# Attention's values and gates of two neighbouring chunks by seven block products in place of eight

### Which function is being tuned?

```python
xn = _layernorm(x)                      # (8, 2048, 1024)
x = x + attn(xn) + ffn(xn)

# attention: 4 heads, key width 256, value width 512 per head
q = split(x @ Wq, dk) * dk ** (-0.5)
k = split(x @ Wk, dk)
v = split(x @ Wv, dv)
gk = log_sigmoid(x @ Wgk1 @ Wgk2 + bgk2) / 16        # R = 16
# scan over tokens, per head
S = S * exp(g_t)[:, None] + k_t[:, None] * v_t[None, :];  o_t = q_t @ S
g = (x @ Wg).reshape(b, n, h, dv)
o = o * rsqrt(mean(o * o, -1) + EPS) * g_norm_weight
o = o * (g * sigmoid(g))
attn = o.reshape(b, n, h * dv) @ Wo

# ffn, width 4096
h = relu(x @ w1 + b1);  ffn = h @ w2 + b2
```

### Which lines change?

For a pair of neighbouring chunks, values and gates together are a 2 x 2 block product: rows the two chunks, columns Wv and Wg of the head, depth cut in two halves of 512. It is now made of seven products of 12 matmuls for each of the two pairs of a unit in place of eight half-depth blocks (four products of 24). For it the second phase forms the sums of the weights (seven pieces for four) on GpSimd and stores them split; the sums of x, which the first phase makes already, are stored too, and the rows are paired as neighbours instead of four apart. In attention a ring of three buffers takes the weight pieces and a ring of two the sums of x. In each slot the products of both pairs follow each other, one in each of the two banks. Product 3 is accumulated on 5, and 6, 7 and 4 on 1, in PSUM; after 5, 3 and 2 ScalarE copies the bank to SBUF, after 1, 6 and 7 VectorE adds the bank to such a copy. Slots 4 to 9 hold two products (24 matmuls), slots 10 and 11 one each (12). The four silus stand in slots 7 to 10 in place of 5, 7, 9 and 11. In the second phase the preparation of weights takes 64 jobs over units 8 to 61 in place of 40.

```diff
-    for (mn, w) in (("wq", 2048), ("wk", 2048), ("wv", 4096), ("wg", 4096), ("wo", 4096)):
+    for (mn, w) in (("wq", 2048), ("wk", 2048), ("wo", 4096)):
         WD[mn] = (dscr(f"{mn}_hi", [4, 128, w]), dscr(f"{mn}_lo", [4, 128, w]))
+
+    wvg_d = (dscr("wvg_hi", [4, 128, 7, 2048]), dscr("wvg_lo", [4, 128, 7, 2048]))
+
+    xt_d = dscr("xt_d", [2, 4, 128, 2, JC, 4 * C])
...
+    Wr = [put(kb, f"w_vg{i}", [128, 2, 4, 512], BF16) for i, kb in enumerate((36, 44, 126))]
+    Tr = [put(kb, f"a_xt{i}", [128, 2, 2, 4, C], BF16) for i, kb in enumerate((112, 116))]
...
+    rows_of = lambda n: (8 * bunits[n][1] + 2 * bunits[n][2], 8 * bunits[n][1] + 2 * bunits[n][2] + 1)
...
-    jobs = [(mn, h, q) for h in range(4) for mn in ("wq", "wk", "wv", "wg", "wo")
-            for q in range(2 if mn in ("wq", "wk") else 4)]
...
+    qko = [(mn, h, q) for h in range(4) for mn in ("wq", "wk", "wo") for q in range(4 if mn == "wo" else 2)]
+    VG_ORDER = (4, 5, 1, 7, 6, 2, 3)
+    VG_BUF = {4: 0, 5: 0, 7: 1, 1: 2, 6: 2, 2: 3, 3: 3}
+    jobs = qko + [("wvg", h, kk, i) for h in range(4) for kk in range(2) for i in VG_ORDER]
...
+    upto = lambda n: 0 if n < 8 else (n - 8) * NL // 10 if n < 18 else min(NP, NL + (n - 18) * (NP - NL) // 44)
+    jobs_at = {n: range(NA + upto(n), NA + upto(n + 1)) for n in range(NB)}
...
+    P_SEQ = (5, 3, 2, 1, 6, 7, 4)
+    T_SEQ = (5, 6, 7, 4)
+    P_AT = {4: ((5, 0), (5, 1)), 5: ((3, 0), (3, 1)), 6: ((2, 0), (2, 1)), 7: ((1, 0), (1, 1)),
+            8: ((6, 0), (6, 1)), 9: ((7, 0), (7, 1)), 10: ((4, 0),), 11: ((4, 1),)}
+
+    SILU_AT = {7: 0, 8: 2, 9: 1, 10: 3}
+    SILU_NO = {0: 0, 2: 1, 1: 2, 3: 3}
+    silu_no = lambda ui, j: JC * ui + SILU_NO[j]
...
-        for j in range(JC):
-            names += [("wv", j), ("wg", j)]
+        names += [("p", i, jj) for i in P_SEQ for jj in range(2)]
...
-        def p_vg(ui, mn, j):
-            n = fill_no[ui, mn, j]
+        def p_op(ui, i, jj):
+            n = fill_no[ui, "p", i, jj]
+
             free_bank(n)
-            wh, wl = wsb[mn + "h"], wsb[mn + "l"]
-            for k in range(8):
-                if k % 4 == 0:
-                    te.wait_ge(s_wvgo[mn, k // 4], 32 * (ui + 1))
-                te.matmul(fbank(n)[:], xah[:, j, k, :], wh[:, k, :], start=(k == 0), stop=False)
-                te.matmul(fbank(n)[:], xah[:, j, k, :], wl[:, k, :], start=False, stop=False)
-                last = te.matmul(fbank(n)[:], xal[:, j, k, :], wh[:, k, :],
-                                 start=False, stop=(k == 7))
+            m = 7 * ui + P_SEQ.index(i)
+            te.wait_ge(s_wop[m % 3], 32 * (m // 3 + 1))
+            W = Wr[m % 3]
+            if i in T_SEQ:
+                r = 4 * ui + T_SEQ.index(i)
+                te.wait_ge(s_xt[r % 2], 16 * (r // 2 + 1))
+                xh, xl = Tr[r % 2][:, 0, jj], Tr[r % 2][:, 1, jj]
+            else:
+                j, k0 = {1: (2 * jj, 0), 2: (2 * jj, 4), 3: (2 * jj + 1, 4)}[i]
+                xh, xl = xah[:, j, k0:k0 + 4, :], xal[:, j, k0:k0 + 4, :]
+            for k in range(4):
+                te.matmul(fbank(n)[:], xh[:, k, :], W[:, 0, k, :], start=(i in (5, 2, 1) and k == 0),
+                          stop=False, skip_group_check=True)
+                te.matmul(fbank(n)[:], xh[:, k, :], W[:, 1, k, :], start=False, stop=False,
+                          skip_group_check=True)
+                last = te.matmul(fbank(n)[:], xl[:, k, :], W[:, 0, k, :], start=False, stop=(k == 3),
+                                 skip_group_check=True)
             last.then_inc(s_fill, 1)
...
-        def v_lo(ui, j):
-            n = fill_no[ui, "wv", j]
-            v.wait_ge(s_vhi, ui * JC + j + 1)
-            v.scalar_tensor_tensor(out=vs[ui % 2][j][:, 1, :], in0=fbank(n)[:], scalar=1.0,
-                                   in1=vs[ui % 2][j][:, 0, :], op0=ALU.mult,
-                                   op1=ALU.subtract).then_inc(s_fdve, 1)
+        def p_add(ui, i, jj):
+
+            n = fill_no[ui, "p", i, jj]
+            dst = {1: gs[ui % 2][2 * jj], 6: gs[ui % 2][2 * jj + 1], 7: vt[ui % 2][jj]}[i]
+            v.wait_ge(s_fill, n)
+            v.wait_ge(s_fact, fill_act[fill_no[ui, "p", {1: 2, 6: 3, 7: 5}[i], jj]])
+            v.tensor_tensor(out=dst[:], in0=fbank(n)[:], in1=dst[:], op=ALU.add).then_inc(s_fdve, 1)
+
+        def v_lo_second(ui, jj):
+            dst = vs[ui % 2][2 * jj + 1]
+            v.wait_ge(s_vhi, JC * ui + jj + 1)
+            v.wait_ge(s_fdve, fill_dve[fill_no[ui, "p", 7, jj]])
+            v.tensor_tensor(out=dst[:, 1, :], in0=vt[ui % 2][jj][:], in1=dst[:, 0, :],
+                            op=ALU.subtract).then_inc(s_vl2, 1)
+
+        def v_lo_first(ui, jj):
+            n = fill_no[ui, "p", 4, jj]
+            dst = vs[ui % 2][2 * jj]
+            v.wait_ge(s_vhi, JC * ui + 2 + jj + 1)
+            v.scalar_tensor_tensor(out=dst[:, 1, :], in0=fbank(n)[:], scalar=1.0, in1=dst[:, 0, :],
+                                   op0=ALU.mult, op1=ALU.subtract).then_inc(s_fdve, 1)
...
-            elif i >= 4 and i % 2 == 0:
-                v_lo(ui, (i - 4) // 2)
-            elif i >= 4:
-                silu(ui, (i - 4) // 2)
+            elif i in (7, 8, 9):
+                for op, jj in P_AT[i]:
+                    p_add(ui, op, jj)
+                if i == 9:
+                    for jj in range(2):
+                        v_lo_second(ui, jj)
+            elif i > 9:
+                v_lo_first(ui, i - 10)
+            if i in SILU_AT:
+                silu(ui, SILU_AT[i])
...
-        def v_hi(ui, j):
-            n = fill_no[ui, "wv", j]
-            sc.wait_ge(s_fill, n)
+        def v_free(ui, j):
+
             if ui > 1:
                 sc.wait_ge(s_kv, 2 * ((ui - 2) * JC + j + 1))
             elif ui == 0:
                 sc.wait_ge(s_ys[Y_PAIR[5 + j // 2]], 32)
             elif j in (1, 2):
                 sc.wait_ge(s_ys[Y_PAIR[4]], 32)
-            act(vs[ui % 2][j][:, 0, :], fbank(n)[:], AF.Copy).then_inc(s_vhi, 1)
+
+        def p_copy(ui, i, jj):
+
+            n = fill_no[ui, "p", i, jj]
+            sc.wait_ge(s_fill, n)
+            if i == 5:
+                v_free(ui, 2 * jj)
+                dst = vt[ui % 2][jj]
+            else:
+                j = 2 * jj + (i == 3)
+                if ui > 1:
+                    sc.wait_ge(s_og, (ui - 2) * JC + j + 1)
+                elif ui == 0:
+                    sc.wait_ge(s_ys[Y_PAIR[7 + j // 2]], 32)
+                dst = gs[ui % 2][j]
+            act(dst[:], fbank(n)[:], AF.Copy).then_inc(s_fact, 1)
+
+        def v_hi_second(ui, jj):
+            v_free(ui, 2 * jj + 1)
+            sc.wait_ge(s_fdve, fill_dve[fill_no[ui, "p", 7, jj]])
+            act(vs[ui % 2][2 * jj + 1][:, 0, :], vt[ui % 2][jj][:], AF.Copy).then_inc(s_vhi, 1)
+
+        def v_hi_first(ui, jj):
+            n = fill_no[ui, "p", 4, jj]
+            sc.wait_ge(s_fill, n)
+            sc.wait_ge(s_vl2, 2 * ui + jj + 1)
+            act(vs[ui % 2][2 * jj][:, 0, :], fbank(n)[:], AF.Copy).then_inc(s_vhi, 1)
 
         def silu(ui, j):
-            n = fill_no[ui, "wg", j]
-            m = ui * JC + j
-            e, gt = es[j % 2], gs[ui % 2][j]
-            sc.wait_ge(s_fill, n)
-            if ui > 1:
-                sc.wait_ge(s_og, (ui - 2) * JC + j + 1)
-            elif ui == 0:
-                sc.wait_ge(s_ys[Y_PAIR[7 + j // 2]], 32)
-            act(gt[:], fbank(n)[:], AF.Copy).then_inc(s_fact, 1)
-            sc.wait_ge(s_fact, fill_act[n])
+            m = silu_no(ui, j)
+            e, gt = es[m % 2], gs[ui % 2][j]
+            sc.wait_ge(s_fdve, fill_dve[fill_no[ui, "p", (1, 6)[j % 2], j // 2]])
             if m > 1:
                 sc.wait_ge(s_sig4, m - 1)
             act(e[:], gt[:], AF.Exp, scale=-1.0).then_inc(s_sig1, 1)
...
-            elif i % 2 == 0:
-                v_hi(ui, (i - 4) // 2)
-            else:
-                silu(ui, (i - 4) // 2)
+            elif i < 7:
+                for op, jj in P_AT[i]:
+                    p_copy(ui, op, jj)
+            elif i == 9:
+                for jj in range(2):
+                    v_hi_second(ui, jj)
+            elif i > 9:
+                v_hi_first(ui, i - 10)
+            if i in SILU_AT:
+                silu(ui, SILU_AT[i])
...
+        def store_xt(m):
+            p, i, z = m // 8, m // 2 % 4, m % 2
+            gp.dma_start(out=xt_d[p, i, :, z].rearrange("p j n -> p (j n)"),
+                         in_=XC[p][:, T_SEQ[i] - 1, z].rearrange("p j a c -> p (j a c)")
+                         ).then_inc(s_xs[p], 16)
...
+        def after_piece(k):
+
+            F0, F1, F2, F3 = pl_in
+            if k < len(qko):
+                if k + 4 < len(qko):
+                    prep_load(k + 4)
+                else:
+                    vg_load(0, in_buf(k))
+                return
+            G, i = (k - len(qko)) // 7, jobs[k][3]
+            more = G + 1 < 8
+            if i == 4:
+                gp.wait_ge(s_plfb[1], 16 * (NL // 4 + G + 1))
```

(138 more changed lines are left out.)

74 lines of the change are left out of this document (40 added, 34 removed).

### Where does the old version spend its time?

One profiled execution on the slowest core, in us unless ns is written; L12 is line 12 of the kernel. 1 busy time (PEld: TensorE's weight loads), 2 busy tenths in 40 slices (PEclk: granted clock), 3 DMA queues, 4 the chain that ended last, 5 costly groups with the idle time before them and its releaser, 6 DMA issues.

```text
span 3082.2 us, 43912 instructions; the slowest of 8 cores (3031.8 to 3082.2 us)
## 1 busy us (share of the span) xinstructions
PE 2881.9 (94%) x13376; PEld 1338.7 (43%) x13376; DVE 1591.6 (52%) x2260; ACT 952.2 (31%) x2064; POOL 1021.6 (33%) x1245
## 2 busy tenths in 40 slices
PE   3699999988999999999999999999999999999997
PEld 2344444433344444444444444444444444444443
DVE  7677676766656566643443433343344434434443
ACT  5445455543211212102222322222232223222322
POOL 5534444433664445210222122222122222222222
PEclk8899999999889999999999999999999999999999
DMA  5347776658788888474033314312341333143201
GB/s 155 116 153 177 176 181 182 181 154 240 204 198 209 200 237 229 149 221 142 15 110 110 103 56 144 109 37 95 117 126 44 105 112 103 53 144 110 66 18 55
DMA packets 157682, 411.03 MB, mean 133 GB/s; under 512 B 13216, under 2 KB 64416, under 8 KB 153360
## 3 DMA queue, kind: packets, MB, share of 16 engines
q1 hardware_dynamic: 129936, 312.53, 32.6%
q0 software_dynamic: 27520, 95.71, 14.6%
HBM read 292.64 MB, written 115.34 MB: 132 GB/s over the span
## 4 chain that ended last, share of the span: by engine, by line
PE 74%; DMA 6%; DVE 6%; issue 5%; ACT 4%; POOL 3%; DVEq 0%; SPq 0%; ACTq 0%; POOLq 0%
PE pb L486 6%; PE pb L484 6%; PE pb L485 6%; PE pb L419 6%; PE pb L422 6%; PE pb L421 6%; PE pb L473 4%; PE pb L471 4%; PE pb L472 4%; PE pb L513 4%; PE pb L515 3%; PE pb L514 3%; PE pb L381 3%; PE pb L384 3%; PE pb L386 3%
## 5 line engine op out<-in xcount | busy, mean ns | idle before, releaser
L812 DVE RECIPROCAL k_e<-k_e 128x512 f32<-128x512 f32 x64 | 214.6, 3353 | 414.2 <-ACT k_e L911 414.2
L769 DVE TENSOR_TENSOR f_acc<-pb,f_acc 128x512 f32<-128x512 f32 x448 | 302.8, 688 | 239.1 <-PE pb L422 225.9
L381 PE MATMUL pb<-a_xc,a_w1c 128*128 128x512 bf16 x896 | 346.1, 386 | 55.5 <-POOL a_xc L1282 30.5
L419 PE MATMUL pb<-b_w2c,b_h 128*128 128x512 bf16 x896 | 352.8, 394 | 25.4 <-DMA b_h<-h_d 13.3
L422 PE MATMUL pb<-b_w2c,b_h 128*128 128x512 bf16 x896 | 352.8, 394 | 0.0
L421 PE MATMUL pb<-b_w2c,b_h 128*128 128x512 bf16 x896 | 352.7, 394 | 0.0
L384 PE MATMUL pb<-a_xc,a_w1c 128*128 128x512 bf16 x896 | 345.8, 386 | 0.0
L386 PE MATMUL pb<-a_xc,a_w1c 128*128 128x512 bf16 x896 | 345.2, 385 | 0.0
L1461 POOL CAST k_phl<-k_p 128x128 bf16<-128x128 f32 x64 | 18.6, 291 | 759.9 <-DVE k_p L875 759.9
L1461 POOL CAST k_Shl<-st_S 128x512 bf16<-128x512 f32 x128 | 77.9, 608 | 405.6 <-DVE st_S L888 308.4
L513 PE MATMUL pb<-w_woh,h_ogh 128*128 128x512 bf16 x512 | 194.0, 379 | 2.8 <-DVE f_acc L854 2.8
(11 more groups left out here) (237 smaller groups left out, 5394.2 us busy)
## 6 DMA issues: line engine op xcount, KB each, us to landing
b_h<-h_d SPq DMA_DIRECT2D x64, 896.0 KB, 7.7
h_d<-a_h SPq DMA_DIRECT2D x32, 1280.0 KB, 5.6
a_w1f<-w_l SPq DMA_DIRECT2D x16, 1024.0 KB, 11.1
h_d<-a_h SPq DMA_DIRECT2D x32, 512.0 KB, 9.0
b_w2f<-w_l SPq DMA_DIRECT2D x16, 1024.0 KB, 13.9
w_wvh<-wv_hi SPq DMA_DIRECT2D x32, 512.0 KB, 8.9
w_wvl<-wv_lo SPq DMA_DIRECT2D x32, 512.0 KB, 10.3
w_wgh<-wg_hi SPq DMA_DIRECT2D x32, 512.0 KB, 10.4
```

The costliest lines, as they stand in the source:

```text
L381: te.matmul(bank[:], W[:, i - 1, 0, k, :], X[:, i - 1, 0, :, k, :], start=(i in (1, 2, 5) and k == 0), stop=False, skip_group_check=True)
L419: te.matmul(bank[:], hh, W[:, i - 1, 0, :], start=(i in (1, 2, 5) and z == 0), stop=False, skip_group_check=True)
L769: v.tensor_tensor(out=acc[j][:, dsl], in0=b_bank(n, i)[:], in1=acc[j][:, dsl], op=ALU.add).then_inc(s_add, 1)
```

### What were the times without the change?

| | before |
|---|---|
| median of 3 runs | 3062.51 us |
| the profiled execution: its own time | 3083.74 us |
| its span on the slowest core | 3082.2 us |
| spans of the 8 cores | 3031.8 to 3082.2 us |
| granted clock, mean of each core | 0.974 to 0.985 |
| TensorE busy | 2881.9 us (94%), 13376 matmuls |
| VectorE busy | 1591.6 us (52%) |
| ScalarE busy | 952.2 us (31%) |
| GpSimd busy | 1021.6 us (33%) |
| DMA | 411.03 MB, mean 133 GB/s |

### What was predicted before the run?

TensorE was taken to set the time in attention. From 3062 us, 82 for removed matmuls came off, and 52 for the gated output's wait and 6 for the first unit were added: about 3038; predicted 3035 us, 8 in 10 between 2985 and 3085.

### Did it help?

Run time went up by 0.58%.

| | before | after |
|---|---|---|
| median of 20 runs | 3061.93 us | 3079.48 us |
| ratio, with 95% interval | | 1.0058 (1.0039 to 1.0076) |
| mean span of the 8 cores, profiled execution | 3049.5 us | 3062.7 us |
| first phase, from the start to the second's first matmul | 721.4 us | 730.2 us |
| second phase, to attention's first matmul | 618.0 us | 630.7 us |

The lower five rows are means over the eight cores, from the start times of the matmuls that open each stage. They add up to the spans. The kernel became 0.6% slower: the removed matmuls were counted as 82 us, but attention's chunks gave 10.7 us, and the first two phases took 21.5 us more. In some executions the cores of one die ran longer at a lower granted clock: the ratios leave these out, and of the run with two silus moved, whose profiled execution was one, cores 0 to 3 are read, which were not touched.

A forecast was written before the change was run, and what follows sets the result against it.

The forecast's parts named there:

- the removed matmuls: In attention, 24 fewer matmuls for a head's values and gates in each of 16 units, worth 80 to 82 us.
- TensorE sets the time in attention: In attention TensorE is busy for 1362.55 of 1400 us at a granted clock of 1.00.
- The gated output comes later: In a unit's last chunk, TensorE's wait grows from 1.1 to about 4.5 us, some 52 us over 15 units.
- an addition and two low parts: VectorE work between the slot's last matmul and the reciprocal, 2.1 us, making 9.7 us in all, 10.3 with hand-overs.
- removed matmuls count in full unless new waits take their place: In attention, fewer matmuls save their whole time, 80 to 82 us, except for new waits of TensorE.
- Longer weight preparation stays under the second phase's matmuls: In the second phase, the longer preparation is hidden under matmuls; no time for it in the sum.
- The first unit waits for operands: In attention's first unit, with nothing between its blocks, TensorE waits 6 us more, from 1.5 MB per 5.2 us of matmuls.
- ring loads land late in every unit: In attention, strongest way to a slower kernel: 4 to 5 us more each unit, 3105 us; slower by over 2%: 0.10.
- 155 GB/s: Transfer rate in attention, up from 91 GB/s by 5 MB a unit of about 80 us; a ring of three mostly holds.

### Why was the prediction wrong?

The prediction was 3035 us, a gain of 27; the kernel takes 3079, a loss of 17.6, inside the range but on the other side.

The main cause: the 82 us of removed matmuls were given back by one wait a unit and by the clock that falls in it. In the 64 chunks 360 matmuls of 0.2157 us are gone, 77.6 us. The wait of TensorE for the gated output grew from 29.5 to 77.9 us in all, 48.4 us. Two smaller waits vanished (4 us for x at a tile's start, 5 us once for a split score), so TensorE's idle time in the chunks grew by 39.0 us. Its busy time fell by 49.7 us only, so 27.9 us are matmuls at half clock behind the wait. That makes the 10.7 us that the chunks gained. Two runs show both parts. With two silus moved one slot later, out of the way of the gated output, the wait was back at 1.4 us, the clock at 1.00, and the chunks took 1533.8 us, which is the 1615.2 of before less the 77.6 and the 4, and the whole kernel took 0.9835 of the time before. And the kernel before, given four more VectorE operations in the same place and nothing else, took 80.0 us more in the chunks for 47.4 us more of waiting, with the same half-clock matmuls, 0.43 us from start to start, behind it. What turned the small gain left in attention into a loss are the first two phases, which took 22 to 31 us more and had no term in the prediction.

1. TensorE sets the time in attention, and 24 matmuls a unit are worth 80 to 82 us: right, in full, once the wait is gone. It was read from busy time and clock of the stretch.

2. The gated output comes later, a wait of 4.5 us in place of 1.1, some 52 us: near the measured 48.4 us (4.66 to 5.0 us a wait), but partly by luck. The 1.1 was misread: the row has 15.1 us in 10 waits, one a unit, which is 1.5 us, and from there to 4.5 it is 45 us. And the path was another. The prediction put an addition and two low parts on VectorE ahead of the reciprocal. Taking both low parts away changed nothing: the wait stayed 4.66 us, and VectorE stood idle for 2.06 us. What held the reciprocal was ScalarE, which makes the values' high part (0.63 us) before the exponential and its plus one (0.61 and 0.63). With ScalarE making the exponential first as well the wait was 3.68 us and the chunks 18.1 us shorter than in the changed kernel.

3. The step that failed in attention: the prediction priced the wait at its own length. It said that "removed matmuls count in full unless new waits take their place", and had no term for what TensorE does behind a wait; it measured 27.9 us, 1.9 us behind each of 15 waits. Behind one of them, on core 3, the four transposes took 1.09 us in place of 0.63 and the next twelve matmuls started every 0.43 us in place of 0.22. The waits for the gated output before were all under 2 us, and behind them the clock stayed at full, so the rows that the prediction read gave no price. The trace of the kernel before had one: near its end, core 3 waited 5.08 us once for a split score, and nine matmuls behind that wait started every 0.43 us. Its first three rows:

```profile
3022.13 0.59 PE L548 MATMUL pb<-h_v,k_phl 128*128 128x512 bf16 x1 [5.08 <-POOL k_phl L1463]
3022.51 0.63 PE L549 MATMUL pb<-h_v,k_phl 128*128 128x512 bf16 x1
3022.94 0.63 PE L550 MATMUL pb<-h_v,k_phl 128*128 128x512 bf16 x1
```

4. The second step that failed: "Longer weight preparation stays under the second phase's matmuls", a term of nothing. From the second phase's first matmul to attention's first, 608.1 to 611.4 us became 625.2 to 630.7 (the first is the mean of a second profiled execution, the other of the six cores of the first one without a stretch at 0.81 of the clock). With four of seven pieces prepared and no sums it was 611.0, so the preparation costs 14 to 20 us. The waits of TensorE for additions fell with it (28.1 to 16.9 us in the mean of the cores), and so did the one for x at the start of attention (6.6 to 2.7 us). How it gets there was only argued: from 800 to 1350 us ScalarE waited 139 us for stores of the pieces and 133 us for GpSimd's sums (in the kernel before, 225 us for loads of the pieces), and the high parts of the second phase's own weights stand behind that in its order.

5. The stores of the sums of x in the first phase had no term at all. Without them that phase was 8 to 11 us shorter, which is all that it had grown by. The prediction looked for the cost of transfers only in attention.

6. The first unit waits for operands, 6 us more: too much. It took 2.1 us less with 24 matmuls gone, which are worth 5.2 us, so the new waiting there was 3 us. That ring loads land late in every unit, the way named for a slower kernel, did not happen: pieces landed in 5.9 and 6.6 us, and TensorE never waited for one in the chunks. Their rate was forecast too high, 155 GB/s where 142 were measured, because a unit was taken as 80 us; it takes 103.

7. At the end 4.5 us are open: from the last matmul to the end of the program it took 11.5 us on every core in place of 7.0, and 7.3 us in the run with four pieces. TensorE's and VectorE's work there is the same.

### What carries over to other kernels?

A wait of TensorE costs its length and what runs at half clock behind it: here a wait of 1.4 us cost itself, and one of 4.7 us cost 1.9 to 2.2 us more than itself in the mean. So find what a change does to the longest wait of each round before counting its matmuls, and look in the trace of before for any wait of that length: what runs behind it is the price. When a removed block of matmuls was also the cover for a chain on the other engines, lay that chain out on every engine it crosses; the engine that ends it need not be the one whose order sets it. Moving two operations (here silus) by one slot was worth 70.6 us, nearly as much as the removed matmuls. Count the preparation and the stores of a cheaper product in the phases where they run, even when those look full of matmuls: here they cost 22 to 31 us, two to three times what attention's chunks gained. And look at the granted clock of each core before taking one profile as the base: two cores at 0.81 for 159 us made the second phase of before look up to 10 us longer than it is.

### What did the runs show of the hardware?

- The clock's fall depends on more than the wait's length. Behind the waits of 1.4 to 1.8 us for the gated output the transposes always took 0.63 us. With a wait of 3.68 us in every unit they took 1.09 us in some units and 0.63 in others, and behind some waits no matmul ran at half clock. Behind waits of 4.6 us and more nearly all ran slow. In attention of the kernel before there were eleven waits of 2.2 to 2.9 us on the eight cores, other than these: behind five of them five to seven matmuls started every 0.43 us, behind six none did. What decides between them was not tried.
- VectorE and GpSimd held each other up. A product of two SBUF tiles on VectorE took 1.24 us in place of 0.28 and ended 0.15 us after the GpSimd subtraction that had begun before it, itself 1.41 us in place of 1.15; so in all 15 units. The Trainium skill, "SBUF — State Buffer", section "SBUF: two separate sides", says that an operation of VectorE with two inputs in SBUF and one of GpSimd that reads SBUF exclude each other for a whole instruction. The first operation's end agrees. The GpSimd operation had in turn begun 0.40 us before the end of VectorE's product ahead (0.92 us in place of 0.69), and took 0.26 us more than elsewhere: both were lengthened, so the waiting went both ways.
